# Mean and variance of a layer norm made by VectorE's statistics instruction instead of ScalarE's accumulating passes, in a sparse graph attention kernel

## The diff under test

ScalarE's part of the layer norm shrinks to the rectified difference. VectorE makes mean and variance with bn_stats and bn_aggr, then the negated mean and the variance plus eps in one small operation each, for tile j+3 at the end of its own step j; it does so for tiles 0 to 2 ahead of the main loop. ScalarE's rectified difference waits for the negated mean by a new semaphore.

```diff
--- before.py
+++ after.py
@@ -123,13 +123,10 @@
         ctx_t = sb("ctx_t", [P, D])
         ctxT = sb("ctxT", [P, C, P])
         product = [sb(f"product{b}", [P, D]) for b in range(2)]
-        square_junk = sb("square_junk", [P, D], BF16)
         diag = sb("diag", [P, DIAGS, P])
         diag_w0 = sb("diag_w0", [P, P])
 
-        row_total = sb("row_total", [P, T])
         neg_mean = sb("neg_mean", [P, T])
-        var_total = sb("var_total", [P, T])
         var_eps = sb("var_eps", [P, T])
         rstd = sb("rstd", [P, T])
         shift = sb("shift", [P, T])
@@ -252,6 +249,7 @@
         used_made = sem("used_made")
         x_in = [sem(f"x_in{b}") for b in range(X_RING)]
         norm_step = sem("norm_step")
+        mean_made = sem("mean_made")
         h_made = sem("h_made")
         var_made = sem("var_made")
         rstd_made = sem("rstd_made")
@@ -670,15 +668,8 @@
                 if j < T:
                     x_b, own = x_t[j % X_RING], slice(j, j + 1)
                     act.wait_ge(x_in[j % X_RING], 16 * (j // X_RING) + 16)
-                    nc.scalar.activation(h_t[:, :], x_b[:, :], ACT.Identity, accum_out=row_total[:, own]).then_inc(norm_step, 1)
-                    act.wait_ge(norm_step, 3 * j + 1)
-                    nc.scalar.activation(neg_mean[:, own], row_total[:, own], ACT.Copy, scale=-1.0 / D).then_inc(norm_step, 1)
-                    act.wait_ge(norm_step, 3 * j + 2)
+                    act.wait_ge(mean_made, j + 1)
                     nc.scalar.activation(h_t[:, :], x_b[:, :], ACT.Relu, bias=neg_mean[:, own]).then_inc(h_made, 1)
-                    nc.scalar.activation(square_junk[:, :], x_b[:, :], ACT.Square, bias=neg_mean[:, own],
-                                         accum_out=var_total[:, own]).then_inc(norm_step, 1)
-                    act.wait_ge(norm_step, 3 * j + 3)
-                    nc.scalar.activation(var_eps[:, own], var_total[:, own], ACT.Copy, scale=1.0 / D, bias=EPS).then_inc(var_made, 1)
 
             def turn_h(j):
                 if j < T:
@@ -827,6 +818,17 @@
                 nc.vector.tensor_scalar(used[:, g * GROUP:(g + 1) * GROUP, :], sorted_record[:, g * GROUP:(g + 1) * GROUP, 0:REST],
                                         float(N), None, ALU.is_lt).then_inc(used_made, 1)
 
+            def find_mean(j):
+                if j < T:
+                    own = slice(j, j + 1)
+                    dve.wait_ge(x_in[j % X_RING], 16 * (j // X_RING) + 16)
+                    nc.vector.bn_stats(stats[:, :], x_t[j % X_RING][:, :]).then_inc(norm_step, 1)
+                    dve.wait_ge(norm_step, 2 * j + 1)
+                    nc.vector.bn_aggr(mean_var[:, :], stats[:, :]).then_inc(norm_step, 1)
+                    dve.wait_ge(norm_step, 2 * j + 2)
+                    nc.vector.tensor_scalar(neg_mean[:, own], mean_var[:, 0:1], -1.0, None, ALU.mult).then_inc(mean_made, 1)
+                    nc.vector.tensor_scalar(var_eps[:, own], mean_var[:, 1:2], EPS, None, ALU.add).then_inc(var_made, 1)
+
             def read_q(j):
                 own = slice(j, j + 1)
                 dve.wait_ge(q_summed, j + 1)
@@ -996,6 +998,8 @@
                 if t == GROUP:
                     read_out_weights()
             find_used(0)
+            for j in range(3):
+                find_mean(j)
             for j in range(T):
                 read_q(j)
                 for g in range(1, GROUPS):
@@ -1032,6 +1036,7 @@
                 if not early and searches:
                     read_out(j - 2)
                     add_tail(j - 1)
+                find_mean(j + 3)
                 if j == T - 3:
                     judge_scans()
             judge()
```

## What the kernel has to compute

```python
def layernorm(x, eps=1e-05):
    m = jnp.mean(x, axis=-1, keepdims=True)
    v = jnp.var(x, axis=-1, keepdims=True)
    return (x - m) / jnp.sqrt(v + eps)

def reference(x, adj, key, value, Wq, bq, Wk, bk, Wv, bv, Wm, bm):   # x, key, value: 4096 x 512; adj: 4096 x 4096
    h = jnp.maximum(layernorm(x), 0.0)
    q = h @ Wq.T + bq
    k = key @ Wk.T + bk
    v = value @ Wv.T + bv
    s = (q @ k.T) / 4096 ** 0.5 * adj               # adj is 0 or 1, about 4 ones in a row
    s = jnp.where(jnp.abs(s) < 1e-05, -1e9, s)
    return x + (jax.nn.softmax(s, axis=-1) @ v) @ Wm.T + bm
```

## The kernel as it stood

| what | value |
|---|---|
| median of 3 runs | 601.04 us (599.51 to 601.18) |
| profiled execution, its own time | 600.08 us |
| span of its profile | 598.4 us |
| mean granted TensorE clock | 0.925 |
| PE busy | 471.1 us (79%) |
| DVE busy | 450.2 us (75%) |
| ACT busy | 382.8 us (64%) |
| POOL busy | 326.2 us (55%) |
| L673 ACT, mean of one (x32): pass that sums x, and its accumulator read | 623 ns and 189 ns |
| L675 ACT, negated mean (x32) | 203 ns |
| L677 ACT, rectified difference (x32) | 722 ns |
| L678 accumulator read (x32) | 187 ns |
| L681 ACT, variance plus eps (x32) | 203 ns |
| PE, DVE, ACT, POOL busy from 240 to 280 us | 35.7, 36.2, 34.0 and 31.3 of 40 us |
| the same from 440 to 480 us | 36.7, 21.7, 16.6 and 29.9 of 40 us |

### Profiler output for the unedited kernel

One profiled execution on the slowest core, in us unless ns is written; L12 is line 12 of the kernel. 1 busy time (PEld: TensorE's weight loads), 2 busy tenths in 40 slices (PEclk: granted clock), 3 DMA queues, 4 the chain that ended last, 5 costly groups with the idle time before them and its releaser, 6 DMA issues. The chain is left out here.

```text
span 598.4 us, 6210 instructions
## 1 busy us (share of the span) xinstructions
PE 471.1 (79%) x1446; PEld 237.1 (40%) x1462; DVE 450.2 (75%) x1538; ACT 382.8 (64%) x571; POOL 326.2 (55%) x357
## 2 busy tenths in 40 slices
PE   0096898796289898797898988998969992699970
PEld 0045444343045444343444434453525451355530
DVE  1999856577878997889589978897947567688720
ACT  4989888779739899996498999933325332243110
POOL 1000417565228856778388567786886775587110
PEclk9997799797779999999799999998979996799996
DMA  8999999998928899999488999666266773476000
GB/s 349 412 416 408 404 377 408 408 412 285 383 67 277 295 340 366 395 409 364 135 276 312 345 365 404 244 226 198 54 223 205 261 264 106 138 233 224 38 36 20
DMA packets 45383, 165.77 MB, mean 277 GB/s; under 512 B 13718, under 2 KB 14230, under 8 KB 41248
## 3 DMA queue, kind: packets, MB, share of 16 engines
q0 software_dynamic: 32784, 85.31, 40.7%
q1 hardware_dynamic: 12560, 80.03, 34.4%
HBM read 185.10 MB, written 8.67 MB: 324 GB/s over the span
## 5 line engine op out<-in xcount | busy, mean ns | idle before, releaser
L571 POOL DMA_INDIRECT ring<-in_kv,sorted_record x184 | 190.2, 1034 | 111.1 <-issue 49.3
L1085 PE MATMUL bank<-w_out,ctxT 128*128 128x512 f32 x256 | 123.9, 629 | 46.2 <-ACT ctxT L691 46.2
L1061 PE MATMUL bank<-w_scores,hT 128*128 128x512 f32 x256 | 117.6, 603 | 5.0 <-ACT hT L686 5.0
L846 DVE CUSTOM_DVE_ANT_0 product<-ring,q_t 128x512 f32<-128x512 f32 x184 | 116.8, 692 | 4.9 <-DMA ring<-in_kv,sorted_record 3.8
L657 ACT ACTIVATE words<-mask,one_bias 128x4096 uint8<-128x4096 f32 x28 | 103.8, 3706 | 11.2 <-DMA mask<-in_adj 11.2
L1098 PE MATMUL bank<-ring,diag 128*128 128x512 f32 x188 | 97.0, 657 | 14.5 <-ACT diag L712 14.3
L1085 PEld LDWEIGHTS bank<-w_out,ctxT 128*128 128x128 f32 x256 | 50.0, 201 | 116.1 <-issue 69.2
L666 ACT ACTIVATE mask<-mask 128x4096 uint8<-128x4096 uint32 x26 | 93.8, 3608 | 0.7
L609 POOL DMA_INDIRECT records<-record,place x32 | 34.0, 1062 | 71.0 <-DVE place L822 61.6
L1061 PEld LDWEIGHTS bank<-w_scores,hT 128*128 128x128 f32 x256 | 47.1, 194 | 53.3 <-issue 47.8
L599 POOL DMA_INDIRECT out<-x_t,sorted_record x32 | 37.2, 1164 | 54.4 <-DVE x_t L913 49.8
(11 more groups left out here) (132 smaller groups left out, 597.1 us busy)
## 6 DMA issues: line engine op xcount, KB each, us to landing
mask<-in_adj SPq DMA_DIRECT2D x28, 2048.0 KB, 10.3
ring<-in_adj SPq DMA_DIRECT2D x4, 2048.0 KB, 22.4
ring<-in_kv SPq DMA_DIRECT2D x8, 1024.0 KB, 14.5
ring<-in_kv,sorted_record POOLq DMA_INDIRECT x184, 6.3
ring<-in_wq SPq DMA_DIRECT2D x1, 1024.0 KB, 17.4
ring<-in_wk SPq DMA_DIRECT2D x1, 1024.0 KB, 23.1
ring<-in_wv SPq DMA_DIRECT2D x1, 1024.0 KB, 28.8
ring<-in_wmT SPq DMA_DIRECT2D x1, 1024.0 KB, 29.0
```

Source lines behind the costliest of these rows:

```text
L571: nc.gpsimd.indirect_dma_start(out=ring[:, position, :], out_offset=None, in_=kv, in_offset=bass.IndirectOffsetOnAxis(ap=sorted_record[:, ...
L846: nc.vector.tensor_tensor_reduce(out=product[s % 2][:, :], in0=ring[:, job.at(s), 0:D], in1=q_t[:, :], scale=INV, scalar=0.0, op0=ALU.mult ...
L1061: nc.tensor.matmul(p_proj[j % 2][:, :], hT[:, c, :], w_scores[:, c, :], start=(c == 0), stop=(c == C - 1))
L1085: nc.tensor.matmul(p_out[:, :], ctxT[:, c, :], w_out[:, c, :], start=(c == 0), stop=False)
```

## Measured

Change in run time: +2.9%.

| | before | changed |
|---|---|---|
| median | 600.62 us (4 runs, 599.51 to 601.18) | 617.73 us (4 runs, 617.68 to 618.46) |
| ratio | | 1.029, 95% interval 1.0272 to 1.0308 |
| span of the profile | 598.4 us | 615.9 us |
| mean granted TensorE clock | 0.925 | 0.917 |
| PE, DVE, ACT busy | 471.1, 450.2, 382.8 us | 472.6, 478.7, 326.3 us |

The change costs 17.1 us. ScalarE was relieved of 56.5 us of busy time and VectorE got 28.5 us more (the durations of its new operations add up to 37 us; neighbouring operations overlap, and busy time counts an overlap once). TensorE's busy time grew by 1.5 us alone, so the slightly lower clock is not where 17 us went.

A forecast was written before the change was run, and what follows sets the result against it. It took VectorE, ScalarE and TensorE as all nearly full from 185 to 400 us. 601 + 5 (VectorE's work there) + 3 (waits for x later) - 1 (ScalarE's relief before 185 us and in the last steps) = 608 us, range 596 to 619.

The forecast's parts named there:

- VectorE stands still in part of it, I add 3 us: After 400 us: VectorE itself now waits for gathered rows of x, where ScalarE had waited 22.9 us; +3 us.
- the stretch for which the prediction had called VectorE full: 185 to 400 us: VectorE, ScalarE and TensorE all nearly full; VectorE had only 19.5 us of waits.
- +5 us: 185 to 400 us: 17 steps ask 22 us more of VectorE against 19.5 us of waits, filled unevenly; +5 us.
- the strongest rival: Without TensorE's 17.4 us ctxT waits, few-slot steps close up and VectorE's extra work fills idle time; 595 us, faster given 0.2.
- TensorE's wait for ctxT: 185 to 400 us: TensorE waited 17.4 us for ctxT, copied behind ScalarE's layer norm; most of that can go.

## Afterwards

### Why the prediction was wrong

**The direction was right, the size was not.** It forecast 608 us, in a range from 596 to 619, from a kernel of 601 us; measured were 617.7, or +17.1 us where +7 was forecast. The measured time lies inside the range, but the sum behind the forecast misses most of the cause.

**The main cause: VectorE stands still for x.** The change moved the first reading of a tile's gathered rows from ScalarE to VectorE. VectorE waited six times, 49.5 us in all, up to 12.1 us, as the rows landed when it had long finished its step. Three of the waits (8.8, 4.5 and 12.1 us) come where GpSimd issues the gather of x behind the 16 gathers of a tile's slots, 1.3 us each; one (5.9 us) where eight scatters of sorted records and three slots stand ahead of it (425.05 to 441.1 us), one (7.3 us) where GpSimd itself had waited for a slot to come free, and one (10.8 us) ahead of the loop, where rows asked for at 96.7 us were there at 109.9 us. With only this wait put into the kernel before, and no new operation, the time rose by 12.8 us, to 612.7 against 599.9 (10.3 to 16.1 us by the interval). That is about three quarters of the loss. With x gathered a step earlier, and all of the new work still there, the changed kernel fell from 617.7 to 595.3 us. The Trainium skill states in "PSUM — Partial Sum Buffer", section "Engine vs sequencer instructions", that "ScalarE/VectorE/GpSimdE queues are strict FIFO". The trace agrees: VectorE sat idle for 8.80 us ahead of bn_stats although everything that its next q operation needed was there; that operation started at 281.66 us where it had started at 271.83 before.

**The step that failed: "VectorE stands still in part of it, I add 3 us".** The mechanism was named, but it was sized for the stretch after 400 us only, where ScalarE's 22.9 us of waits had been read, and at a small share. Even there the reading was too kind: during the longest of ScalarE's waits (11.6 us) VectorE did not do the next tile's scores all the time, it stood still itself for 7.8 us. In truth 24.1 us of VectorE's 49.5 us fall before 400 us: one wait of 10.8 ahead of the loop and 13.3 us in the stretch for which the prediction had called VectorE full. From 400 us on they are 25.3 us. In the trace of the kernel with the wait alone, VectorE's steps fall 6.6 us behind those of the kernel before from step 4 (198 us) to step 18 (398 us), where the prediction had nothing for it, and 6.6 us more from there to step 31, where it had 3. The term measured 12.8 us (the wait alone) to 14.2 us (what gathering x earlier gains in the changed kernel over what it gains in the one before).

**Why 49.5 us of standing still cost 13 and not 49.** The kernel before had late x as well, and paid for it elsewhere. At the end of step 25, ahead of a tile of 16 slots, VectorE already waited 7.8 us for rstd, which GpSimd makes behind the same 16 gathers; the changed kernel waits 12.1 us in its place and is 5.4 us later for it. Twice the kernel before lost 5 to 6 us one step afterwards, as ScalarE's wait for x delayed ctxT, that delayed TensorE, and that VectorE: at 290 us it waited 6.38 us for TensorE's count behind the output product, and at 449 us 5.44 us for the output product. Lines of its trace:

```profile
443.24 5.88 PE L1085 MATMUL bank<-w_out,ctxT 128*128 128x512 f32 x8 [5.27 <-ACT ctxT L691]
...
449.37 0.69 DVE L913 TENSOR_TENSOR x_t<-bank,x_t 128x512 f32<-128x512 f32 x1 [5.44 <-remote]
...
497.43 0.75 DVE L834 SCALAR_TENSOR_TENSOR q_t<-bank,rstd,b_scores 128x512 f32<-128x512 f32 x1 [7.75 <-POOL rstd L617]
```

With x gathered a step earlier in the kernel before, these two steps became shorter, from 26.7 to 20.9 us and from 16.5 to 10.4 us (step 25 became longer, as VectorE's wait for rstd in it grew from 7.8 to 12.3 us). The changed kernel had no such wait on VectorE there and got 5.7 and 7.6 us back (late by 9.8 us, then 4.1; late by 15.3 us, then 7.7). Of the 7.6 us some 2 are clock: the eight matmuls of the output product took 5.88 us in the kernel before, where the granted clock was 0.62 from 443.3 to 449.0 us, mostly the lower level of 1.2 GHz, after TensorE had stood idle for 5.27 us, and 3.70 us in the changed kernel, with 1.00 from 450.3 to 454.0 us after 3.39 us of idleness. The 8.2 us lost ahead of the loop came back before step 8 (+0.4 us).

VectorE's wait and GpSimd's also feed each other at the end. The waits of the changed kernel from 505 to 540 us:

```profile
DVE stats L825 <- DMA x_t<-in_x,sorted_record: 19.4, 2, 12.1
...
POOL ring L569 <- DVE ctx_t L907: 14.9, 1, 14.9
```

GpSimd stood 14.9 us for a slot that VectorE's tail work frees, and the gather of x stood behind it in GpSimd's order, so x was late for VectorE once more (7.3 us). The kernel before had the same order and smaller waits: GpSimd stood 10.35 us for that slot, and x was 4.8 us late, for ScalarE. In this step the changed kernel fell behind by another 3.9 us.

**The term for VectorE's work, "+5 us" from 185 to 400 us, failed too, and its miss was hidden.** The new operations measured 1.17 us a tile where 1.3 was put, and the stretch holds some 15 steps (4 to 17 whole and parts of two) where 17 were counted: 15 x 1.3 is 20 us, just the 19.5 us of VectorE's waits there. With ScalarE's relief the work cost nothing in this stretch. In the six steps from 302.7 to 380.9 us, with no wait for x, the changed kernel took 78.2 us, the kernel before 78.9, and the kernel with the same operations on landed rows but ScalarE's part left in 79.9: ScalarE's relief paid for the work, as the strongest rival said. From step 4 to step 18 that kernel with the work alone fell 5.1 us behind the kernel before, while with x gathered a step earlier in both kernels ("x early in both" from here on) the changed one gained 1.6 us on the other. So the +5 fits the work without the relief, and that it agrees with the 3.7 us that work and relief together cost over the whole kernel (595.3 - 591.6, with x early in both) is luck: those arise after 400 us. TensorE's wait for ctxT fell from 17.4 to 5.1 us in the stretch from 185 to 400 us, as forecast; TensorE waited 11.7 us for the diagonals instead, where it had waited 3.3.

**The rival, 595 us,** was that with TensorE's waits for ctxT gone VectorE's new work fills idle time alone. It had the mechanism of this relief right and left the wait for x out. With the wait removed by an earlier gather the changed kernel took 595.3 us; but the kernel before gains by that edit as well (591.6 us), so this is no gain of the change.

**Still open.** The wait alone and the work alone add up to 12.8 + 7.7 = 20.5 us, 3.4 us more than the change costs. Each of the two is known to some 3 us only, so the difference may be noise; ScalarE's relief and the overlap of the two were not separated. What it costs that ScalarE now waits for VectorE's mean (52.7 us in the changed kernel) has no run of its own; it is in the 3.7 us that remain with x early in both, and those are not clear of noise. In that pair the changed kernel also shows TensorE busy for 476.6 us at a mean clock of 0.911, against 465.8 us at 0.925; how much of the 3.7 us is clock is open too.

### What to carry to other kernels

When work moves to another engine, look first at what its first operation waits for, and what of that engine's own ready work stands behind it. A wait that the old engine can partly spare holds up on the new one all that was ready to run; here six waits for gathered rows cost 13 us, and the work itself, netted against the relief, 3.7 us, which is not clear of noise. Read the old engine's waits for that input over the whole span, by occurrence, and compare each with the time at which the new engine gets there; then issue the input a step earlier before moving the reader.

### What the runs showed of the hardware

A gather of 128 rows of 2 KB (256 KB) took 6.1 us in the median from issue to landing in the changed kernel, between 3.3 and 15.6 us, while mask tiles and slots were on their way as well. The Trainium skill gives, in "DMA: Bandwidth & Descriptors", section "Anatomy of one DMA — SWDGE (gpsimd) path", a fit of 2.0 us plus the bytes at 436 GB/s for a transfer issued by GpSimd, an estimate of 2.6 us here. The fastest gather of this case, 3.3 us, comes nearest to it, the median is over twice as long, and the measurement decides.

In the changed kernel GpSimd was busy for 1.0 us with each gather of a slot and, where many stand in a row, issued one every 1.3 us, so the 16 gathers of one tile held back whatever stood behind them by some 21 us (an estimate, 16 x 1.3).
